# Recurrence of a selective scan: the decay table in SBUF, and an extra bf16 product on TensorE every four steps

### What does this kernel compute?

```python
xc = silu(conv(x @ in_w.T))          # 4 taps along time
A = -exp(clip(A_log, -5, 2))         # 128 x 32, the same for every step: the decay table
Bm, Cm = xc @ B_w.T + B_b, xc @ C_w.T + C_b
def step(s, t):
    x_t, b_t, c_t = t
    s = clip(s * A + b_t[:, None, :] * x_t[:, :, None], -10.0, 10.0)
    y = sum(c_t[:, None, :] * s, axis=-1)
    return s, y
```

### Which lines change?

The copy of the decay table to PSUM goes, with its semaphore, and L1318 reads the table in SBUF. In the bank thus set free TensorE writes, in every quad after the contraction, a product of a matrix of ones with ones: 128 x 128 weights and 512 columns, in bf16. Nobody reads the result.

```diff
@@ scan
-        b_biased, wb_made, cm_zeroed, cm_made, decay_placed, u_made, steps, y_made, y_taken = map(
-            sem, ("b_biased", "wb_made", "cm_zeroed", "cm_made", "decay_placed", "u_made", "steps", "y_made", "y_taken"))
+        b_biased, wb_made, cm_zeroed, cm_made, u_made, steps, y_made, y_taken = map(
+            sem, ("b_biased", "wb_made", "cm_zeroed", "cm_made", "u_made", "steps", "y_made", "y_taken"))
...
-        u_bank, y_bank, side, decay_bank, prep = T.bank[0:4], T.bank[4], T.bank[5], T.bank[6], T.bank[7]
-        decay = decay_bank[:, 0:HALVES * D].rearrange("p (h d) -> p h d", h=HALVES)
+        u_bank, y_bank, side, idle, prep = T.bank[0:4], T.bank[4], T.bank[5], T.bank[6], T.bank[7]
+        decay = T.a_table
...
                     if q >= 1:
                         contract(q - 1)
+                    pe.matmul(idle[:], T.all_ones[:], spread(T.all_ones[:], [[0, 4], [1, P]]), start=True, stop=True)
...
-                dve.tensor_copy(decay_bank[:, 0:HALVES * D], T.a_table[:].rearrange("p h d -> p (h d)")).then_inc(decay_placed, 1)
...
-                dve.wait_ge(decay_placed, 1)
                 dve.wait_ge(cm_zeroed, 1)
```

### What did one profiled run look like?

How to read it: one execution, slowest core, us unless ns; L and a number is a source line. 1 busy time by engine, 2 the same in 40 slices (tenths; PEclk the granted TensorE clock), 3 DMA queues, 4 the chain that set the end, 5 groups by cost and what they waited for, 6 DMA issues and landing times. The chain is left out here.

```text
span 887.1 us, 15868 instructions
## 1 busy us (share of the span) xinstructions
PE 699.6 (79%) x5129; PEld 515.3 (58%) x5129; DVE 638.2 (72%) x2766; ACT 278.1 (31%) x941; POOL 381.7 (43%) x445
## 2 busy tenths in 40 slices
PE   5548996268999998998978999999999724699800
PEld 4427996145666656555656656666665522699800
DVE  7664773348898888898868898879889666377422
ACT  3203654214321124423324423212322321265400
POOL 0066421875354464454554444414431006543075
PEclk9998998556585557656757655557555655699955
DMA  9502221100000000000100000000000000222133
GB/s 279 146 15 64 70 60 38 39 0 2 1 1 1 17 10 1 1 1 2 48 1 1 1 2 1 25 1 2 1 1 1 25 24 16 51 71 65 34 87 103
DMA packets 41137, 29.03 MB, mean 33 GB/s; under 512 B 5408, under 2 KB 37760, under 8 KB 41056
## 3 DMA queue, kind: packets, MB, share of 16 engines
q1 hardware_dynamic: 36032, 18.67, 7.5%
q0 software_dynamic: 4544, 9.32, 4.6%
q10 hardware_dynamic: 480, 0.04, 0.0%
HBM read 16.61 MB, written 11.40 MB: 32 GB/s over the span
## 5 line engine op out<-in xcount | busy, mean ns | idle before, releaser
L1326 DVE CUSTOM_DVE_ANT_0 sc_state<-sc_scaled,bank 128x128 f32<-128x128 f32 x1024 | 246.0, 280 | 78.3 <-PE bank L976 76.8
L976 PE MATMUL bank<-sc_xd,sc_wb 32*128 32x256 f32 x1024 | 250.8, 602 | 21.4 <-DVE sc_state L1326 20.9
L1318 DVE TENSOR_TENSOR sc_scaled<-sc_state,bank 128x128 f32<-128x128 f32 x1024 | 243.2, 277 | 0.0
L976 PEld LDWEIGHTS bank<-sc_xd,sc_wb 32*128 32x128 f32 x1024 | 144.8, 285 | 86.8 <-DVE sc_state L1326 51.2
L991 PE MATMUL bank<-sc_state,sc_cm 128*32 128x128 f32 x2048 | 125.0, 387 | 0.8 <-issue 0.8
L610 ACT ACTIVATE e_hidden<-bank,e_weights 128x128 f32<-128x128 f32 x312 | 88.9, 369 | 91.2 <-PE bank L576 75.7
L991 PEld LDWEIGHTS bank<-sc_state,sc_cm 128*32 128x32 f32 x2048 | 69.5, 147 | 76.7 <-issue 35.1
L660 POOL DMA_INDIRECT e_rows<-tokens,take_from x78 | 77.5, 994 | 65.0 <-PE bank L568 45.3
L585 PE MATMUL bank<-e_weights,e_hidden 128*128 128x128 f32 x624 | 87.8, 286 | 12.4 <-ACT e_hidden L610 11.7
L625 DVE COPY e_weights<-tables 128x1156 f32 x78 | 67.6, 867 | 33.9 <-issue 33.9
L585 PEld LDWEIGHTS bank<-e_weights,e_hidden 128*128 128x128 f32 x624 | 80.4, 202 | 14.0 <-ACT e_hidden L610 13.0
(11 more groups left out here) (229 smaller groups left out, 847.8 us busy)
## 6 DMA issues: line engine op xcount, KB each, us to landing
ffn_out<-e_outs SPq DMA_DIRECT2D x78, 64.0 KB, 1.5
tokens<-xn SPq DMA_DIRECT2D x8, 512.0 KB, 4.8
x<-L_attn_x SPq DMA_DIRECT2D x4, 512.0 KB, 6.3
tables<-L_ffn_W SPq DMA_DIRECT2D x1, 2048.0 KB, 9.3
tables<-L_ffn_W SPq DMA_DIRECT2D x8, 256.0 KB, 7.2
out<-x SPq DMA_DIRECT2D x8, 256.0 KB
e_rows<-tokens,take_from POOLq DMA_INDIRECT x78
tables<-L_ffn_b SPq DMA_DIRECT2D x1, 512.0 KB, 6.3
```

The source lines that it names most:

```text
L976: last = pe.matmul(u_bank[pair % 4][:, h * 256:(h + 1) * 256], wb[rows, m, h, a, :], xd[rows, m, :, :].rearrange("p i d -> p (i d)"), star ...
L1318: dve.tensor_tensor(scaled[:, h, :], state[:, old, h, :], decay[:, h, :], ALU.mult).then_inc(steps, 1)
L1326: dve._custom_dve(ADD_CLIP, out=state[:, new, h, :], in0=scaled[:, h, :], in1=u_bank[pair % 4][:, at:at + D], s0=10.0, s1=-10.0).then_inc( ...
```

### How long did it take before?

| | |
|---|---|
| device time, median of 3 runs | 868.14 us (864.04 to 873.03) |
| span of the profiled execution | 887.1 us |
| mean granted TensorE clock | 0.681 |
| busy share TensorE / VectorE / ScalarE / GpSimd | 79% / 72% / 31% / 43% |
| recurrence, busy of 505 us (195 to 700 us): TensorE, VectorE, ScalarE, GpSimd | 477.5, 436.6, 156.2, 222.3 us |
| granted TensorE clock in that stretch | 0.59 |

### What did the forecast say?

VectorE's four operations per step were taken to set the recurrence's pace, with some waits for TensorE. Stalls of 105 us less 65 returned gave plus 40, less some 3 for PSUM reads: about 905 us, range 842 to 950.

### What happened to the run time?

The edit cost 4.2% of the run time.

The kernel takes 902.84 us (900.69 to 906.75) after the change, against 870.24 us for the kernel before on the same chip: the ratio is 1.042, with a 95% interval of 1.0354 to 1.0486. It is slower.

The account below looks back on a forecast made before the run.

Parts of the forecast that it names:

- VectorE's products are held up by GpSimd's two-input instructions: In the recurrence, L1318 with two SBUF operands would stall as L814 did: 1.55 us beside GpSimd's 2.36 us product.
- 105 us of new stalls: Recurrence: VectorE's added delay from GpSimd's 153 us of two-operand work in about 240 pieces, less some 0.2 us each.
- allowance of 0.2 us: Recurrence: time per GpSimd piece that VectorE can spend on the clipping operation, so not counted as stall.
- 65 us of waits for TensorE come back, of 78 at most: Recurrence: stalls let TensorE get ahead, so 65 of the 78.3 us VectorE idles before L1326 return.
- The sum, plus 40 us: Whole change: 105 us of stalls less 65 us of returned waits, before some 3 us for PSUM reads saved.
- Some 3 us saved on PSUM reads: Recurrence: reading the decay table from SBUF would save some 3 us of PSUM reads.
- 36 to 72 us of TensorE for the products of ones, with room made by the stalls: Recurrence: 128 products, 0.28 us each at nearly full clock, 0.56 at half; VectorE's stalls make room for them.
- More work may lift the clock: Recurrence: the added products may raise TensorE's granted clock, near half in most slices; no size given.
- The strongest other way: Recurrence: clock stays high, GpSimd delays VectorE 45 us against 75 returned, about 838 us; faster by over 1% given 0.22.

### Why was the prediction right, and which of its terms were off?

The prediction said slower, 905 us; measured were 902.84 us against 870.24 for the kernel before, a ratio of 1.042 (1.0354 to 1.0486). The main cause of the measured outcome is the decay table's new place: with the table in SBUF and no product of ones at all, the kernel took 905.68 us against 868.97. The product of state and decay then reads two operands from SBUF and is held up while GpSimd's elementwise instructions read SBUF: its mean went from 277 to 356 ns, 1024 times. With GpSimd's elementwise work cut to one column per instruction, the table in SBUF cost 1.5 us (850.91 against 849.41 us) and the mean product took 282 ns.

- **VectorE's products are held up by GpSimd's two-input instructions.** This was read from one small normalization product that took 1.55 us beside a GpSimd product of 2.36 us, and it held. With every two-input instruction of GpSimd in the state-space layer turned into a one-input one, the changed kernel came down from 902.84 to 874.63 us; the same edit took 4.5 us off the kernel before.
- **105 us of new stalls.** It was 79 ns x 1024 = 81 us, some 5 us of which are the median product, 282 ns in place of 277, and some 76 us the hold-ups. The 105 were GpSimd's 153 us of two-input work less 0.2 us for each of about 240 instructions. That count is wrong: the two-input groups that make up the 153 us are 186 instructions, which by the same rule gives 116 us and a forecast of 916 us. So it was the allowance of 0.2 us that was too small: (153 - 76) / 186 is about 0.4 us. In the trace of the changed kernel, 126 of the 134 products over 0.3 us lie beside two-input instructions and hold nearly all of the delay; four beside one-input instructions hold 0.5 us.
- **65 us of waits for TensorE come back, of 78 at most.** This was the term most off: 35 us came back (one profiled execution of each kernel), and only 56 us lay inside the recurrence, since 20.8 us were one wait ahead of its first step. A look at when the waits happen, not at their sum alone, would have shown that much.
- **The sum, plus 40 us.** The recurrence grew by 32.4 us. The stalls were taken 24 us too large and what comes back 30 us too large; that the sum came out within 3 us is largely their cancelling, which is luck. 81 - 35 = 46 us leaves 14 us: 5 us are other idle time of VectorE that went too, and its busy time rose by 73, not 81 us, of which some 5 us are its other instructions in the recurrence (30.0 us after, 34.6 before).
- **Some 3 us saved on PSUM reads.** Not there, and the sign was wrong: the median product took 282 ns with the table in SBUF and 277 with it in PSUM, and the same 282 and 277 with GpSimd's work cut away.
- **36 to 72 us of TensorE for the products of ones, with room made by the stalls.** They took 66.6 us of busy time, and they cost nothing that could be measured: with them the changed kernel took 902.84 us, without them 905.68. That the slowed VectorE makes the room fits a run in which it isn't slowed: in the kernel before, with its table left in PSUM, the same columns as two products every four steps gave a ratio of 1.0272 (1.0201 to 1.0344). As these two also lie elsewhere, inside the contraction, the reason is not shown by that run alone.
- **More work may lift the clock.** It did, from 0.56 to 0.66 of full speed in the recurrence (a mean of the two levels, 1.2 and 2.4 GHz), between the kernel with only the table moved and the whole change; VectorE's waits inside the recurrence went from 26.0 to 20.7 us, so there was little left to give. In the kernel before with the ones added it did not rise in the recurrence of the profiled execution (0.59).
- **The strongest other way**, that GpSimd delays VectorE by less than half of what was feared while 75 us come back, failed in both halves: 81 us of delay, 35 us back.

### What carries over to other kernels?

Before a VectorE operand moves from PSUM to SBUF, count what GpSimd does meanwhile: a VectorE instruction with two SBUF operands waits for GpSimd's two-input instructions (2.25 us for a pair of products that takes 0.48 us alone), and a small one already in the trace shows how long. Split a sum of waits by when they fall before counting on getting it back. Filler work on TensorE cost nothing that could be measured where VectorE was held up, and some 24 us (0.0272 x 869) where it was not, there as two products inside the contraction. The table alone cost 36.7 us and both together 33 us, so effects of this kind are not to be added.

### What did the runs show of the hardware that was not expected?

A one-input GpSimd instruction with its input in SBUF also delays VectorE's two-operand products, but not for its whole length: a pair of products lost 0.2 us beside one of 0.92 us; beside one of 2.84 us a pair was through 1.39 us before GpSimd's end, and the next pair passed undisturbed in 0.48 us. In the changed kernel with only such instructions the mean product stayed at 309 ns, 27 above the 282 with GpSimd's work cut away. The Trainium skill, page "SBUF — State Buffer", section "SBUF: two separate sides", has whoever of VectorE (with two SBUF inputs) and GpSimd (reading SBUF) starts first hold the shared pair of ports for the whole instruction. For GpSimd's two-input instructions the trace agrees: a pair of products beside one of 2.40 us was through 0.35 us after that had ended. For one-input ones these runs do not, and the measurement decides. What makes the first part of a one-input instruction hold and the rest not, stays open.

The granted clock of the recurrence rose with the added products (0.56 without them, 0.66 with them, the table in SBUF), but did not stay up: in the changed kernel's 40 slices it still goes between 0.5 and 0.8 through the recurrence.
